# First group of a fused decoder layer reordered: residual on VectorE in steps 4 to 7, weights split two steps ahead, decay rows stored in step 1, norm in pairs

## The edit

In the first group:

- SyncE loads the weights of h0 ahead of the parameters, and stores the decay rows in step 1, with the loads of the first four rows behind them, where it did so in step 2. It no longer waits for the residual there.
- ScalarE and GpSimd cast and split the tiles of step 1 before step 0 and then run two steps ahead; from step 4 they are one ahead again.
- The norm's statistics, power and scaling go in pairs of tiles.
- `u_in` is gone. The residual is begun as x(1 + r) - mean r, one VectorE operation for each tile, in steps 4 to 7.
- VectorE does `dt_w` before the taps of B0 and `dt_sum` ahead of step 0. TensorE runs 16 products of the identity before the norm. GpSimd splits the dt weights only when all tiles are normed.

```diff
--- before.py
+++ after.py
@@ -35,6 +35,7 @@
 MASKED = -1e30
 CTX = 512
 FH, FD, FM = 16, 32, 128
+WARM = 16
 MAGIC = 1.5 * 2.0 ** 23
 B_STEP, C_STEP = 4, 6
 
@@ -79,6 +80,14 @@
     if is_last(n):
         return step_tiles(n, t + 1) if t < CT else []
     return step_tiles(n, t + 1) if t + 1 < CT else step_tiles(n + 1, 0)
+
+
+def prepared_at(n, t):
+
+    if not is_first(n) or t > 3:
+        return following(n, t)
+    ahead = step_tiles(0, t + 2) if t < 3 else []
+    return ahead[:2] if t < 3 else step_tiles(0, 4)[2:]
 
 
 def after_following(n, t):
@@ -192,6 +201,7 @@
         mv = sb("mv", [P, TT, 2])
         rstd = sb("rstd", [P, TT])
         rstds = sb("rstds", [P, 2, TT])
+        resc = sb("resc", [P, 2, TT])
         ssum = sb("ssum", [P, TT])
         rgrp = sb("rgrp", [P, TT])
         qs = sb("qs", [P, 4])
@@ -320,7 +329,6 @@
 
         e_flat = e[:, :, :, :, :, :].rearrange("p s h k b i -> p (s h k b i)").rearrange("p (a n) -> p a n", n=TOK)
         v = gate
-        u_in = e_flat[:, 0:TT, :]
         sp_e, sp_w, sp_v, sp_a = (gate[:, i, :] for i in range(4))
         sp_c, sp_l = e_flat[:, 4, :], e_flat[:, 5, :]
         dt_h, acs = z[:, 0, :], z[:, 1, :]
@@ -394,6 +402,7 @@
                 sp.dma_start(res[:, t, :], x[t * P:(t + 1) * P, :]).then_inc(s_x[t], 16)
             sp.dma_start(wdt_raw, w_dt).then_inc(s_wdt, 16)
             load_in(0, ("B0", 0))
+            load_in(0, ("h", 0))
             loads = [(nw[:, :], norm_w), (hcol[:, 0:1], dt_bias), (hcol[:, 1:2], a_log), (conv0[:, :], conv_first),
                      (d2[:, :], d_skip), (gn_in[:, :], gnorm), (convp[:, :, :], conv_par),
                      (qs[:, :], quant.partition_broadcast(P))]
@@ -424,7 +433,6 @@
                     sp.dma_start(acs_dram[:, k, :, :], acs.rearrange("p (b c i) -> p c b i", b=BATCH, c=2)
                                  [:, min(k, 1), :, :]).then_inc(s_acs, 16)
                 sp.wait_ge(s_acs, 16 * 3)
-                sp.wait_ge(s_res, TT)
 
             def step(n, t):
                 if t + 1 < CT and not (is_first(n) and t < 3):
@@ -439,7 +447,6 @@
                     sp.wait_ge(s_dtw, 1)
                     load_out(0, 0)
                     load_out(0, 1)
-                if is_first(n) and t == 2:
                     store_acs()
                     for q in range(E_RING):
                         load_rows(0, q)
@@ -447,7 +454,7 @@
                     return
                 load_out(*lagged(n, t, 1))
 
-            for tile in step_tiles(0, 0) + step_tiles(0, 1):
+            for tile in step_tiles(0, 0)[1:] + step_tiles(0, 1):
                 load_in(*tile)
             for t in range(CT):
                 step(0, t)
@@ -491,9 +498,11 @@
             pool.iota(dcol[:, :], [[P, DK]], base=0, channel_multiplier=1,
                       allow_small_or_imprecise_dtypes=True).then_inc(s_iota, 1)
 
-            pool.wait_ge(s_var, 2)
-            pool.tensor_tensor(rstds[:, :, :], rstds[:, :, :], half[:, :, :], ALU.pow).then_inc(s_rst, 1)
+            for k, two in enumerate((slice(0, 2), slice(2, 4))):
+                pool.wait_ge(s_var, 2 * k + 2)
+                pool.tensor_tensor(rstds[:, :, two], rstds[:, :, two], half[:, :, two], ALU.pow).then_inc(s_rst, 1)
             pool.wait_ge(s_pa, 2)
+            pool.wait_ge(s_nt, TT)
             pool.tensor_tensor(wo_lo[:, dt_slot, :], wdt_raw, wo_hi[:, dt_slot, :].bitcast(F32),
                                ALU.subtract).then_inc(s_dtw, 1)
 
@@ -544,12 +553,8 @@
                 pool.wait_ge(s_ms, m + 1)
                 pool.tensor_tensor(rgrp[:, :], ssum[:, :], half[:, 0, :], ALU.pow).then_inc(s_r, 1)
 
-            def start_residual(k):
-                pool.wait_ge(s_u, k + 1)
-                pool.tensor_tensor(res[:, k, :], res[:, k, :], u_in[:, k, :], ALU.add).then_inc(s_res, 1)
-
             def step(n, t):
-                tiles = following(n, t)
+                tiles = prepared_at(n, t)
                 lead = is_first(n) and t < 4
                 if not lead:
                     decays_off(*lagged(n, t, 2))
@@ -559,18 +564,16 @@
                     decays_off(0, 0)
                 for tile in tiles[:-1]:
                     split_in(*tile)
-                if not (is_first(n) and t < 2):
+                if not is_first(n):
                     rows_arrived(n, t)
-                    if is_first(n) and t == 2:
-                        rows_arrived(0, 0)
-                        rows_arrived(0, 1)
-                split_in(*tiles[-1])
+                for tile in tiles[-1:]:
+                    split_in(*tile)
+                if is_first(n) and t >= 2:
+                    for c in ((0, 1, 2) if t == 2 else (t,)):
+                        rows_arrived(0, c)
                 m, q = lagged(n, t, 3)
                 if q and not lead:
                     add_square(m, q)
-                if is_first(n) and t == 0:
-                    for k in range(TT):
-                        start_residual(k)
                 if is_first(n) and t == 2:
                     mask_rows(0, 0)
                     mask_rows(0, 1)
@@ -584,7 +587,7 @@
                     split_out(0, 1)
 
             split(0, 0)
-            for tile in step_tiles(0, 0):
+            for tile in step_tiles(0, 0) + step_tiles(0, 1):
                 split_in(*tile)
             for t in range(CT):
                 step(0, t)
@@ -742,10 +745,11 @@
             act.wait_ge(s_par, 16 * 8)
             act.activation(hcol[:, 2:3], hcol[:, 1:2], ACT.Exp).then_inc(s_pa, 1)
             cast(0, 0, 16)
+            cast_in(0, ("h", 0))
             act.wait_ge(s_nT, TT)
             for k in range(DK):
                 act.activation(h_hi[:, k, :], ps_o[:, k, :], ACT.Copy, scale=nw[:, k:k + 1]).then_inc(s_nhi, 1)
-            for tile in step_tiles(0, 0):
+            for tile in step_tiles(0, 0)[1:] + step_tiles(0, 1):
                 cast_in(*tile)
             dt_exp()
             tap0_first(("B0", 0))
@@ -818,25 +822,26 @@
             dve.memset(ones[:, :], 1.0)
             dve.memset(ones_b[:, :], 1.0)
             dve.memset(one_row, 1.0)
+            for k, pair in enumerate(((0, 1), (2, 3))):
+                two = slice(pair[0], pair[1] + 1)
+                for t in pair:
+                    dve.wait_ge(s_x[t], 16)
+                    dve.bn_stats(stats[:, t, :], res[:, t, :]).then_inc(s_v, 1)
+                for t in pair:
+                    dve.wait_ge(s_v, 4 * k + 2)
+                    dve.bn_aggr(mv[:, t, :], stats[:, t, :]).then_inc(s_v, 1)
+                dve.wait_ge(s_v, 4 * k + 4)
+                dve.tensor_scalar(rstds[:, 0, two], mv[:, two, 1], EPS, None, ALU.add).then_inc(s_var, 1)
+                dve.wait_ge(s_var, 2 * k + 1)
+                dve.scalar_tensor_tensor(rstds[:, 1, two], rstds[:, 0, two], EPS, mv[:, two, 1], ALU.mult, ALU.add)\
+                   .then_inc(s_var, 1)
+            chain[0] = 2 * TT
             for t in range(TT):
-                dve.wait_ge(s_x[t], 16)
-                dve.bn_stats(stats[:, t, :], res[:, t, :]).then_inc(s_v, 1)
-            for t in range(TT):
-                dve.wait_ge(s_v, t + 1)
-                dve.bn_aggr(mv[:, t, :], stats[:, t, :]).then_inc(s_v, 1)
-            chain[0] = 2 * TT
-            dve.wait_ge(s_v, 2 * TT)
-            dve.tensor_scalar(rstds[:, 0, :], mv[:, :, 1], EPS, None, ALU.add).then_inc(s_var, 1)
-            dve.wait_ge(s_var, 1)
-            dve.scalar_tensor_tensor(rstds[:, 1, :], rstds[:, 0, :], EPS, mv[:, :, 1], ALU.mult, ALU.add)\
-               .then_inc(s_var, 1)
-            dve.wait_ge(s_rst, 1)
-            for t in range(TT):
+                dve.wait_ge(s_rst, t // 2 + 1)
                 dve.tensor_scalar(v[:, t, :], res[:, t, :], mv[:, t, 0:1], rstds[:, 1, t:t + 1],
                                   ALU.subtract, ALU.mult).then_inc(s_nt, 1)
-            for t in range(TT):
-                dve.tensor_scalar(u_in[:, t, :], res[:, t, :], mv[:, t, 0:1], rstds[:, 0, t:t + 1],
-                                  ALU.subtract, ALU.mult).then_inc(s_u, 1)
+            step_of(dve.tensor_scalar(resc[:, 0, :], rstds[:, 0, :], 1.0, None, ALU.add))
+            step_of(dve.tensor_tensor(resc[:, 1, :], mv[:, :, 0], rstds[:, 0, :], ALU.mult))
             dve.wait_ge(s_par, 16 * 8)
 
             for k in range(DK):
@@ -846,6 +851,11 @@
             dve.tensor_copy(curc[:, :], convp[:, 0, :]).then_inc(s_curc, 1)
             dve.tensor_scalar(skipgn[:, :, CT:2 * CT], gn_in[:, :].rearrange("p (g t) -> p g t", g=GROUPS),
                               0.5, None, ALU.mult)
+
+            def start_residual(k):
+
+                dve.tensor_scalar(res[:, k, :], res[:, k, :], resc[:, 0, k:k + 1], resc[:, 1, k:k + 1],
+                                  ALU.mult, ALU.subtract).then_inc(s_res, 1)
 
             def dt_abs():
                 dve.wait_ge(s_dt, 1)
@@ -1054,14 +1064,14 @@
                     dve.wait_ge(s_ou, CT * n)
```

(11 more changed lines are left out.)

## What the kernel has to compute

```python
def mamba(x):                       # x: 2 x 256 x 512, after a layernorm
    h = x * rsqrt(mean(x * x) + eps) * norm_w
    proj = einsum('bsd,od->bso', h, in_proj_w)      # gate 8192, hid 8192, B 1024, C 1024, dt 128
    gate, hBC, dt = split(proj)
    hid, B, C = split(silu(causal_conv(hBC, conv_w, conv_b)))   # 4 taps
    dt = softplus(dt + dt_bias)
    A_cs = cumsum(-exp(A_log) * dt)                 # in chunks of 128 tokens
    y = (C B^T * exp(segsum(A))) (hid * dt) + Y_off + Dp * hid   # 128 heads, 8 groups
    y = groupnorm(y * silu(gate)) * gnorm_w
    return x + einsum('bsd,od->bso', y, out_proj_w)
x = x + mamba(layernorm(x))
x = x + fake_quant(layernorm(x)) @ fake_quant(ctx)
x = x + unpermute(gelu(permute(layernorm(x)) @ up) @ down)      # 16 heads
```

## Baseline

| | before |
|---|---|
| median of 3 runs | 857.4 us (856.6 to 858.46) |
| the profiled execution | 855.8 us, span 854.1 us |
| TensorE matmul busy | 785.1 us (92%) |
| VectorE busy | 729.8 us (85%) |
| GpSimd busy | 595.2 us (70%) |
| ScalarE busy | 539.1 us (63%) |
| mean DMA rate | 130 GB/s |

### Profiler output for the unedited kernel

How to read it: one execution, slowest core, us unless ns; L and a number is a source line. 1 busy time by engine, 2 the same in 40 slices (tenths; PEclk the granted TensorE clock), 3 DMA queues, 4 the chain that set the end, 5 groups by cost and what they waited for, 6 DMA issues and landing times.

```text
span 854.1 us, 14287 instructions
## 1 busy us (share of the span) xinstructions
PE 785.1 (92%) x4164; PEld 619.3 (73%) x4166; DVE 729.8 (85%) x943; ACT 539.1 (63%) x1124; POOL 595.2 (70%) x489
## 2 busy tenths in 40 slices
PE   4666999999999999999999999999999899887488
PEld 3545878777788778777877878778878777765165
DVE  6757998999899988898899899998999999985833
ACT  3346767576766767676676667767676666652532
POOL 4446877978877887797788777887878678761120
PEclk9987999999999999999999999999999999999579
DMA  5254434433444444433443444434334444400001
GB/s 171 62 179 152 157 136 161 141 132 125 152 155 160 147 147 160 160 130 117 146 160 134 147 160 160 147 118 157 136 134 156 172 144 154 136 25 25 1 0 50
DMA packets 44049, 111.12 MB, mean 130 GB/s; under 512 B 5748, under 2 KB 6644, under 8 KB 44020
## 3 DMA queue, kind: packets, MB, share of 16 engines
q1 hardware_dynamic: 44020, 110.76, 37.7%
HBM read 109.30 MB, written 1.44 MB: 130 GB/s over the span
## 4 chain that ended last, share of the span: by engine, by line
PE 87%; DVE 5%; issue 4%; POOL 2%; ACT 1%; DMA 1%; SPq 0%; DVEq 0%; POOLq 0%
PE ps_in L1220 16%; PE ps_in L1221 15%; PE ps_in L1222 15%; PE ps_y L1331 8%; PE ps_o L1220 8%; PE ps_o L1222 7%; PE ps_o L1221 7%; PE ps_y L1334 3%; PE ps_t L1293 3%; PE ps_o L1474 1%; PE ps_t L1305 1%; PE ps_o L1503 1%; POOL res L549 1%; PE ps_t L1343 1%; POOL w_lo L503 1%
## 5 line engine op out<-in xcount | busy, mean ns | idle before, releaser
L503 POOL TENSOR_TENSOR w_lo<-raw,w_hi 128x512 fp32r<-128x512 f32 x144 | 230.8, 1624 | 137.7 <-ACT w_hi L624 126.8
L1220 PE MATMUL ps_in<-h_hi,w_hi 128*128 128x512 f32 x560 | 225.6, 403 | 0.0
L1221 PE MATMUL ps_in<-h_lo,w_hi 128*128 128x512 f32 x560 | 218.6, 390 | 0.0
L1222 PE MATMUL ps_in<-h_hi,w_lo 128*128 128x512 f32 x560 | 218.2, 390 | 0.0
L679 ACT ACTIVATE e<-e,nag 128x256 f32<-128x256 f32 (+1 forms) x512 | 183.5, 444 | 6.6 <-POOL e L523 6.6
L934 DVE SCALAR_TENSOR_TENSOR hid<-ps_in,curc,hid 128x510 f32<-128x510 f32 x186 | 138.3, 744 | 5.9 <-ACT hid L644 1.5
L1220 PEld LDWEIGHTS ps_in<-h_hi,w_hi 128*128 128x128 f32 x560 | 105.1, 188 | 31.1 <-issue 10.9
L644 ACT ACTIVATE hid<-ps_in,curc 128x512 f32<-128x512 f32 x62 | 48.2, 778 | 122.3 <-PE ps_in L1222 122.3
L1222 PEld LDWEIGHTS ps_in<-h_hi,w_lo 128*128 128x128 f32 x560 | 105.2, 188 | 22.6
L1221 PEld LDWEIGHTS ps_in<-h_lo,w_hi 128*128 128x128 f32 x560 | 105.4, 188 | 19.6
L534 POOL TENSOR_TENSOR e<-e,gm 128x512 f32<-128x512 f32 x64 | 99.2, 1549 | 24.6 <-DVE gm L976 24.6
(11 more groups left out here) (214 smaller groups left out, 1226.5 us busy)
## 6 DMA issues: line engine op xcount, KB each, us to landing
e<-acs_rows SPq DMA_DIRECT2D x64, 768.0 KB, 4.4
raw<-in_w_in SPq DMA_DIRECT2D x144, 256.0 KB, 4.7
rawo<-in_w_out SPq DMA_DIRECT2D x64, 256.0 KB, 4.0
craw<-in_ctx SPq DMA_DIRECT2D x8, 256.0 KB, 5.0
res<-in_x SPq DMA_DIRECT2D x4, 256.0 KB, 3.4
out_x<-res SPq DMA_DIRECT2D x4, 256.0 KB, 2.2
acs_rows<-z SPq DMA_DIRECT2D x3, 128.0 KB, 2.8
rawo<-in_w_dt SPq DMA_DIRECT2D x1, 256.0 KB, 4.6
```

The costliest lines, as they stand in the source:

```text
L503: pool.tensor_tensor(w_lo[:, slot, :], raw[:, slot, :], w_hi[:, slot, :].bitcast(F32), ALU.subtract).then_inc(s_lo, 1)
L1220: pe.matmul(dst, lh, rh, start=first, stop=False)
L1221: pe.matmul(dst, lh, rl, start=False, stop=False)
L1222: return pe.matmul(dst, ll, rh, start=False, stop=last)
```

## On the chip

New time over old: 0.9898, so faster.

The changed kernel takes 848.68 us (848.23 to 849.32) against 857.47 us (856.6 to 858.46) before, both as the median of 4 runs: 8.8 us less, a ratio of 0.9898 with a 95% interval of 0.9876 to 0.9919. The forecast was 846.0 us with a range of 841.5 to 851.5 us.

A forecast was written before the change was run, and what follows sets the result against it. The prediction took TensorE as the bound from about 80 us on, starved before that. From 857.4 us it took 11.7 us (8.8 + 1.6 + 1.3) and gave back 0.3 us: 846.0 us, range 841.5 to 851.5 us.

The forecast's parts named there:

- The lead-in starves TensorE: Before about 80 us TensorE starves, working 0.60 us in 60 to 70 us; from about 80 us on it is the bound.
- the chain through the rows: Scan ends at 36.8 us, store issues at 45.60, GpSimd waits 7.87 us for rows; masks, exponentials, h3's tap 0, first turned tile follow.
- Storing in step 1 takes away 8.8 us: On SyncE, storing the decay rows behind only early-free loads removes the delay from 36.8 to 45.60 us: 8.8 us.
- Splitting ahead is parallel to the chain and is not added: Splitting weights two steps ahead removes TensorE's 6.3 us wait, before and parallel to the chain, so nothing is added.
- The norm (1.6 us): The scan comes about 1.6 us earlier, as the norm's first pair hides most of the 1.77 us power wait.
- the dt arithmetic (1.3 us): The scan comes about 1.3 us earlier, as the dt arithmetic no longer stands behind the taps of B0.
- The GpSimd additions that leave: The additions taken off GpSimd were ahead of its idle time, so removing them saves nothing directly.
- the sum: The predicted gain: 8.8 us for the store plus 1.6 and 1.3 us for an earlier scan, 11.7 us.
- The residual's four operations cost 0.3 us: Four added VectorE operations of 0.95 us, 3.8 us in steps 4 to 7 where TensorE is the bound, counted as 0.3 us.
- The rival forecast of about 860 us: VectorE's taps hold step 3's later chain; almost no gain, 3.8 us lost less 1.6 us; chance of slower 0.04.
- Its other half: The rival's claim that step 3's later chain is held by VectorE, which must finish all its taps first, not the rows.
- the store's term: The 8.8 us counted for storing the decay rows in step 1 on SyncE.

## Review

### Why the prediction came out as it did

The time, 848.68 us, lies in the forecast range and on the forecast side, 2.7 us above the likeliest value. The gain was put at 11.7 us less 0.3 us and is 8.8 us. The main cause of the gain is that the decay rows are stored when VectorE's scan is done: at 31.93 us, where SyncE held the store until 45.60 us. The second cause is that the scan itself ends earlier, at 31.90 in place of 36.80 us.

Kernels that differ in one part give each its price:

| kernel | us | step |
|---|---|---|
| the old kernel | 858.0 | |
| with only the weights cast and split two steps ahead | 851.92 | -6.1 |
| with all of the change but the store's move | 847.33 | -4.6 |
| the whole change | 848.68 | +1.35 |

The first two steps are clear of the noise. The last is not: the whole change was measured beside an old kernel at 857.47 us, the others beside 858.0 us, and the intervals overlap. With only the store moved the old kernel took 851.74 us, 6.3 us less. So either part alone frees the store, and they do not add.

- **The lead-in starves TensorE, and the chain through the rows ends it: right.** The first product with the output weights moved by 6.75 us (78.87 to 72.12 us) and the profiled times by 6.8 us. The full stretch behind passed it on undiminished.
- **"Storing in step 1 takes away 8.8 us": the wrong part got the credit, and the term was too large.** The store had waited in SyncE's queue behind a weight load that needed the split of h2, and the changed kernel has that split at about 28.5 us in place of 45.2 us. With the store put back in step 2 and all else kept, it still went out at 31.76 us, and the kernel took 847.33 us. Beside the early splits the move gains nothing. It puts the load of h4 behind 3 MB of rows, and ScalarE waits 2.35 us for it ahead of tap 0 of h2. Freeing the store, by either way, was worth 6.1 to 6.3 us and not 8.8.
- **"Splitting ahead is parallel to the chain and is not added": wrong.** By itself it gave 6.1 us. TensorE's 6.3 us wait for split weights and the hold on the store ended with the same split of h2, at about 45.2 us.
- **The norm (1.6 us) and the dt arithmetic (1.3 us) start the scan earlier: right in direction, too small.** All parts but the splits and the store's move gave 4.6 us together, in place of 2.9. The scan began at 30.63 in place of 33.51 us, 2.88 us earlier, and that this is the forecast 2.9 is luck: the first `h_lo` came 15.50 - 12.51 = 3.0 us earlier, where 1.6 was forecast, and the dt projection took about 1.5 us more in that execution. That leaves 1.4 us for the dt arithmetic.
- **The GpSimd additions that leave "save nothing directly": wrong.** The two scans shrank from 3.29 to 1.27 us without the additions beside them, 2.0 us that the sum put at nothing.
- **The sum took the chain through the rows as the only one: the step that made the forecast gain too large.** Once the rows come with the scan's end, VectorE's own order ends last: the taps up to h2, its copies of the dt rows and decays, then the scores on TensorE, and only then the projection of h3. With only the store moved, the first exponential came at 56.81 in place of 60.78 us and had last waited for VectorE's copy and no more for rows. From the end of the scan to the first output product it took 42.1 us in the old kernel and 37.7 us both with only the splits moved and with all but the store's move; so what sets those two apart, 4.6 us in the medians, lies ahead of the scan's end. In the whole change it took 40.2 us, with the load of h4 in this chain. Moving h3's projection ahead of the scores, into the 13.7 us that TensorE sits idle there, gave 846.34 us, 2.3 us less, and brought the first output product 2.3 us forward; putting the store back brought it 2.7 us forward. The two were not run together, and that they add is not shown.
- **The residual's four operations cost 0.3 us: no cost was seen.** Cut to 8 of 512 columns they left the time at 848.99 us, though they take 1.14 us each (median) and 0.95 us was assumed. The rival forecast of about 860 us, in which this extra work on VectorE takes the gain away, falls with it. Its other half, that VectorE and not the rows holds the later chain, came true once the rows were early.

That the time fell within 2.7 us of the forecast is in part luck: the store's term was 2.7 us too large, the scan's 1.7 us too small, and the 1.35 us that the store's move seems to cost was not in the sum.

Not run alone are the norm in pairs, the order of the dt arithmetic, the early load of h0 and the residual's move off GpSimd. How the 4.6 us divides among them stays open; the traces show only where the scan starts and how long it takes.

### What to carry to other kernels

A DMA that leaves late is held by the instruction ahead of it in its queue: find what that one waits for, as it may be freed elsewhere, and a move and a freeing are then two ways to one gain, not two gains. When a chain is shortened by more than ten microseconds, follow each engine's order from the new time on, since the next wait was hidden behind it: here TensorE had the work it could do (h3) behind the work it couldn't (the scores). A small load that is needed soon may belong ahead of a large transfer: here that took away a wait of 2.35 us in the trace, and 1.35 us in the medians, within their noise. To price the parts of a change, measure kernels that differ by one part each, and in the traces count from an event that both share, here the end of the scan, since the start of an execution varies by itself.

### What the hardware showed that was not expected

- **VectorE next to GpSimd.** The norm's scaling, 128x512 fp32, took 0.95 us each (3.82 us for four) with GpSimd splitting weights beside most of it, and 0.50 us in the changed kernel, where GpSimd splits the dt weights only when the norm is done; beside the first two it ran only the 128x4 power. The two scans took 3.29 us beside GpSimd's residual additions and 1.27 us without them; 3.30 us again in the kernel with only the splits moved, which keeps those additions. In the Trainium skill, "SBUF — State Buffer", section "Who interferes with whom", a VectorE instruction with two SBUF inputs contends with a GpSimd one that reads SBUF, and one in a two-port mode contends with GpSimd. The scans, with two SBUF inputs, agree; whether the scaling ran in such a mode no row shows.
- **The clock in the lead-in.** After 13.7 us of idle the granted clock was 0.50, the 1.2 GHz level, in 54 to 56 us, and h3's 12 products took 4.4 us (54.71 to 59.08), where g1's took 3.0 us at 1.00, the 2.4 GHz level (35.47 to 38.45). The clock in the first projection changed between executions: at 14 to 16 us it was 0.50 in the changed kernel's trace and 1.00 in that of the kernel with the cut residual, which is the same up to there, and the scan began at 30.63 and 29.19 us. The old kernel varied too: its dt projection took 3.0 us in its own trace, 4.5 us in that with only the store moved and 5.5 us in that with only the splits moved, though both are the same up to there. A difference of 1.4 us in the start of one trace is thus no evidence of an edit.
- **Identity products before the norm.** With them the transposes took 0.27 us each, without them 0.42 us, at a recorded clock of 1.00 in both. That record does not always follow the pace: with only the store moved it reads 1.00 at 17 to 19 us, where each product of the dt projection took 0.63 us, as at 0.50 elsewhere. No gain in the kernel's time was seen.
